# Routing stage: a batch's turn, logits, counts and places at other points of the next batch

## What was changed

On TensorE, with P0 to P5 for the six projections of batch b, the order was P0 P1 P2 turn(b-1) P3 logits(b-1) P4 P5 counts(b-1). It becomes P0 P1 turn P2 logits P3 counts P4 P5. On VectorE `choose(b-1)` follows the add of tile 2 where it followed that of tile 3, and `place(b-1)` follows the add of tile 3, ahead of the adds of tiles 4 and 5 and of `norm(b)`; before it followed `norm(b)`. What follows the last batch is unchanged.

```diff
-        TURN_AT, LOGITS_AT = 2, 3
+        TURN_AT, LOGITS_AT, COUNTS_AT = 1, 2, 3
...
                         if not first(b) and t == LOGITS_AT:
                             logits(b - 1)
-                    if not first(b):
-                        counts(b - 1)
+                        if not first(b) and t == COUNTS_AT:
+                            counts(b - 1)
...
                         add(b, q, t)
                         if not first(b) and t == LOGITS_AT:
                             choose(b - 1)
+                        if not first(b) and t == COUNTS_AT:
+                            place(b - 1, 1 - q)
                     norm(b, q)
-                    if not first(b):
-                        place(b - 1, 1 - q)
```

## What the kernel has to compute

```python
h = h + _L0_attn_ref(_layernorm(h), Wq, Wk, Wv, Wo)    # h: 8 batches x 768 tokens x 256
xf = _layernorm(h).reshape(-1, 256)
logits = xf @ Wr + br                                  # 8 experts
topk_w, topk_idx = jax.lax.top_k(logits, 2)
topk_w = jax.nn.softmax(topk_w, axis=-1)
gate = jnp.sum(jax.nn.one_hot(topk_idx, 8) * topk_w[..., None], axis=1)
hh = jax.nn.relu(jnp.einsum('th,ehf->etf', xf, W1) + b1[:, None, :])
y = jnp.einsum('etf,efh->eth', hh, W2) + b2[:, None, :]
out = jnp.einsum('te,eth->th', gate, y)
h = h + out
```

## The kernel as it stood

| | before |
|---|---|
| median of the runs | 2365.11 us |
| the profiled execution's own time | 2366.71 us |
| its span in the trace | 2364.9 us |
| TensorE (PE) busy, share of the span | 2061.5 us, 87% |
| VectorE (DVE) busy | 1784.2 us, 75% |
| ScalarE (ACT) busy | 1073.1 us, 45% |
| GpSimd (POOL) busy | 883.2 us, 37% |
| first scatter to last scatter of the routing stage | 1682.5 to 1896.6 us |

### Its profile

The page is one execution under the profiler, slowest core; times in us unless marked ns, Lnnn a source line. Parts: engine busy times, 40 slices in busy tenths (PEclk is TensorE's granted clock), DMA queues, the critical chain, the costliest instruction groups (busy, mean ns, idle before and its releaser), DMA issues. The chain is left out here.

```text
span 2364.9 us, 58768 instructions
## 1 busy us (share of the span) xinstructions
PE 2061.5 (87%) x21124; PEld 1243.0 (53%) x21125; DVE 1784.2 (75%) x3243; ACT 1073.1 (45%) x2468; POOL 883.2 (37%) x841
## 2 busy tenths in 40 slices
PE   0369999999999999999999999886999469999990
PEld 0234444444444444444444444334877459999990
DVE  8679999999999999999999999971444524444442
ACT  2045556656656655665655665640111124444430
POOL 1015525534534544444454352300233524444440
PEclk6689999999999999999999999997989679999995
DMA  5234455345445444544543544426766269888878
GB/s 156 59 92 112 112 126 128 112 117 122 127 105 122 125 116 116 134 115 105 146 115 94 143 109 117 126 56 214 241 199 230 83 184 213 212 212 210 211 177 324
DMA packets 194707, 343.87 MB, mean 145 GB/s; under 512 B 48576, under 2 KB 127936, under 8 KB 194496
## 3 DMA queue, kind: packets, MB, share of 16 engines
q1 hardware_dynamic: 159936, 289.18, 44.4%
q0 software_dynamic: 20736, 32.91, 7.1%
q10 hardware_dynamic: 13824, 18.88, 2.2%
HBM read 228.00 MB, written 105.02 MB: 141 GB/s over the span
## 5 line engine op out<-in xcount | busy, mean ns | idle before, releaser
L712 ACT ACTIVATE a_prob<-ps_s,a_nmax 128x768 f32<-128x768 f32 x768 | 685.7, 897 | 580.0 <-DVE a_nmax L799 580.0
L799 DVE TENSOR_REDUCE a_nmax<-ps_s 128x1 f32<-128x768 f32 x768 | 694.6, 943 | 49.6 <-PE ps_s L643 44.4
L805 DVE STREAM_TRANSPOSE a_probT<-a_prob 128x768 f32<-128x768 f32 x768 | 700.2, 950 | 1.5 <-PE ps_o L650 1.5
L643 PE MATMUL ps_s<-a_kT,a_qT 64*128 64x384 f32 x3072 | 615.9, 515 | 54.5 <-ACT a_prob L712 50.3
L650 PE MATMUL ps_o<-a_probT,a_vrep 32*64 32x384 f32 x12288 | 560.8, 491 | 6.4 <-DVE a_probT L805 4.5
L643 PEld LDWEIGHTS ps_s<-a_kT,a_qT 64*128 64x128 f32 x3072 | 260.3, 186 | 391.4 <-ACT a_prob L712 274.6
L775 POOL TENSOR_TENSOR a_o<-a_o,a_invrow 128x1536 f32<-128x1536 f32 x32 | 110.0, 3438 | 791.5 <-ACT a_o L720 791.5
L650 PEld LDWEIGHTS ps_o<-a_probT,a_vrep 32*64 32x64 f32 x12288 | 243.6, 132 | 293.6 <-issue 129.8
L469 POOL TENSOR_TENSOR a_prod<-a_raw,a_table 128x384 f32<-128x384 f32 x304 | 294.1, 1002 | 29.1 <-DVE a_qp L474 22.1
L1347 POOL DMA_INDIRECT acc_d<-e_y,e_row_i x104 | 161.6, 1554 | 249.0 <-DVE e_y L1367 245.8
L978 PE MATMUL ps_ra<-wo,r_oT 128*128 128x256 f32 x768 | 190.4, 405 | 33.8 <-DMA r_oT<-oT_d 23.2
(11 more groups left out here) (210 smaller groups left out, 1307.2 us busy)
## 6 DMA issues: line engine op xcount, KB each, us to landing
e_w<-in_L_ffn_W_dram SPq DMA_DIRECT2D x104, 512.0 KB
a_qT<-q_d SPq DMA_DIRECT2D x124, 384.0 KB, 9.1
a_vrep<-v_d SPq DMA_DIRECT2D x128, 192.0 KB, 3.9
a_invrow<-inv_d SPq DMA_DIRECT2D x64, 384.0 KB, 5.3
oT_d<-a_o SPq DMA_DIRECT2D x32, 768.0 KB, 3.2
r_oT<-oT_d SPq DMA_DIRECT2D x64, 384.0 KB, 6.3
q_d<-a_qp SPq DMA_DIRECT2D x31, 768.0 KB, 3.9
e_x<-xs_d SPq DMA_DIRECT2D x104, 132.0 KB
```

The costliest lines, as they stand in the source:

```text
L643: last = pe.matmul(S[:, s % 2, r, 0:HALF], qT[rows, par, 2 * hp + c, P * t:P * t + P], kT[rows, par, :], start=True, stop=True)
L712: act.activation(prob[:, s % RING, :].rearrange("p (r k) -> p r k", r=2), S[:, s % 2, :, 0:HALF], ACT.Exp, bias=nmax[:, s % RING:s % RING ...
L799: v.tensor_reduce(nmax[:, s % RING:s % RING + 1], S[:, s % 2, :, 0:HALF], AX.XY, ALU.max, negate=True).then_inc(max_ready, 1)
L805: v.transpose(turned(par, s), prob[:, s % RING, :]).then_inc(t_ready, 1)
```

## Measured

Run time went up by 0.89%.

The changed kernel took 2384.82 us (median, 2375.97 to 2390.05) against 2364.25 us before: a ratio of 1.0089, 95% interval 1.0071 to 1.0106. It is 20.6 us slower. The ratio is of the means of the fast runs; one run of the kernel before, of 2590.85 us, is not among them.

The account below looks back on a forecast made before the run. TensorE was taken to set the pace in the routing stage; 4 us (mask wait) + 3.4 us (last scatters) = 7.4 us, with 1 us counted for the stall, gave a forecast of 2357 us, a gain of 8 us, range 2343 to 2368 us.

Parts of the forecast that it names:

- The counts' wait for the mask goes, 4 us: TensorE's counts matmul waited 6.9 us for VectorE's mask; with a whole projection between logits and counts, 4 us should go.
- The last batch's scatters no longer wait, 3.4 us: At the stage's end, GpSimd's last scatters start some 8 us sooner, so their 3.4 us wait for the previous batch goes.
- The turn, behind two projections only, keeps 1.9 us of slack, and the places fit in: On TensorE 1.9 of 5.2 us slack remain after the normalised rows; VectorE's 3.2 us place fits beside two projections, 7 us.
- An unexplained stall, which holds VectorE for 7.74 us, may shrink a little, 1 us: Mid-batch stall ahead of the logits' bias may shrink as scatters spread into quieter time; counted as 1 us in all.
- The way to the other side that was named: Stall delays place and normalisation; TensorE waits about 2 us more in each of seven batches, +14 us, 2379 us.

## Looking back

### Why the prediction missed

Measured: the change made the kernel 20.6 us slower (ratio 1.0089, interval 1.0071 to 1.0106); forecast was a gain of 8 us, 2357 us, with a range of 2343 to 2368 us.

**The main cause.** Placing the tokens ahead of the normalisation starts GpSimd's 12 indirect scatters of a batch earlier within the batch. These scatters go with a disturbance of the other engines, a window: from some 12 to 15 us after the first of them TensorE often starts only one matmul per 0.7 to 1.4 us, and signals of TensorE that are due reach VectorE and ScalarE only about 17 us after that first scatter (in one batch each: 17.18 us in the kernel before, 17.14 in the changed one, 17.22 and 17.42 with either half of the change). Before, this window lay on the last two projections, with the logits already done. After the change it lies between the turn and the logits. With the new order on TensorE kept and only the places put back behind the normalisation, the kernel took 2360.7 us (ratio 0.9994). With the places ahead and turn and logits in their old spots it took 2388.3 us (1.0105). With the scatters replaced by plain transfers, the kernels before and after took 2324.0 and 2326.5 us, so without scatters the change costs 2.5 us at most of its 20.6. The loss is the window, met at another point of the batch.

**How it costs.** On TensorE, from the groups by line of the routing stage: the logits' matmuls went from 24.5 to 39.5 us busy (+15.0), since TensorE, mostly idle in the window, came out of it at a granted clock of 0.50 instead of 1.00; the waits for ScalarE's copies, which themselves wait for the turn's late signal, went from 0.7 to 8.2 us (+7.5); the projections' gaps grew from 10.0 to 14.2 us (+4.2) and their busy time by 2.0 us. Against it stand 4.2 us less of waiting for the mask. That adds up to 24.5 us; the busy times of neighbouring groups overlap in part, and by start times the last choice of experts comes 21.0 us later (1891.42 against 1870.45 us). The stage's tail, from that choice to the first load of the next stage, is 5.2 us shorter (37.8 us before, 32.6 after), which leaves the 15.8 us at that load. Not all of the low clock is new: in the kernel before it read 0.50 from 1786 to 1788 us too, behind the logits. New is that the logits themselves run on it.

**Step by step.** *The counts' wait for the mask goes, 4 us*: right, 6.9 became 2.7 us. *The last batch's scatters no longer wait, 3.4 us*: right in kind, 3.4 us between slot numbers and first scatter became 0.8, a gain of 2.6 us. *The turn, behind two projections only, keeps 1.9 us of slack, and the places fit in*: right enough, its wait for the normalised rows was 5.2 us in all and is 5.7, though the slack was 0.9 us in the batch read (rows ready at 1780.14 us, turn at 1781.04 us). *An unexplained stall, which holds VectorE for 7.74 us, may shrink a little, 1 us*: this is the step that failed. In place of a gain of 1 us the stall brought the 20.6 us of loss. It was in the trace, in six of the eight choices of experts, and it was priced by hope instead of being tied to something. The kernel before has what ties it, the first scatter, the turn and VectorE's release in two batches:

```profile
1712.55 0.96 POOL L967 DMA_INDIRECT xs_d<-r_xn,r_idx  x1 [14.99 <-DVE r_idx L1143]
1714.97 1.47 PE L986 MATMUL ps_rx<-ident,r_xn 128*128 128x128 f32 x12
1729.74 0.21 DVE L1104 TENSOR_TENSOR r_lg<-ps_rl,br 128x48 f32<-128x48 f32 x1 [4.22 <-remote]
...
1745.07 0.96 POOL L967 DMA_INDIRECT xs_d<-r_xn,r_idx  x1 [17.65 <-DVE r_idx L1143]
1746.33 1.47 PE L986 MATMUL ps_rx<-ident,r_xn 128*128 128x128 f32 x12
1762.25 0.21 DVE L1104 TENSOR_TENSOR r_lg<-ps_rl,br 128x48 f32<-128x48 f32 x1 [7.74 <-remote]
```

From the first scatter it is 17.19 and 17.18 us to the release, from the turn 14.77 and 15.92 us. The batch behind them (scatter 1774.87, turn 1776.15, release 1792.02 us) gives 17.15 and 15.87 us; with it and its neighbour alone the turn would have looked as good an anchor as the scatter. The change moves the scatters; so the stall moves with them, and one has to ask on what it lands.

The way to the other side that was named (the stall delays places and normalisation, and the turn waits, 2379 us) had the stall as its source and was near in size by luck, since its path was another: the turn did not wait longer. What waited were the logits, and what they lost most by was the clock.

**Reading TensorE's ends.** The changed kernel's record has the turn end at 1782.51 us and ScalarE start on it at 1788.88 us. The Trainium skill ("Perfetto Trace Analysis", section "Summary: the profiler window per engine type") says that TensorE's recorded end is an estimate and that the signal's way is not in the record. The trace agrees that the recorded end is not when the others may start: 6.4 us lie between. The trace does not tell whether the signal or the work itself was late.

**Instruction fetch as another reading.** The Trainium skill ("Runtime: NRT & Kernel Launch", section "Instruction fetch mechanics") says that a taken branch out of the fetched code stalls an engine until a DMA has brought the code. If that were the window, it would stand at the loop's jump. In these traces it ends some 17 us behind the first scatter wherever that is in the code, also beside the last batch's projections, which are outside the loop (first scatter at 1840.31 us, ScalarE released at 1857.40 us), and is gone without the scatters. The trace shows no stall at the jump: the four projections around the border of two batches took 14.04 or 14.05 us each time. Nor does it show code being fetched: the changed kernel's record has no packet on the instruction queues from 1700 to 1858 us, a stretch with five such windows.

**What stays open.** Why indirect scatters do this: the list of indices, the scattered rows in DRAM, the pace of issue or GpSimd's loop. Traffic alone does not: with plain transfers the DMA engines moved up to 398 GB/s as well, with no window. Also open is why some signals come late well before 17 us: VectorE was released as "remote" 8.7 us after the first scatter in two batches of the kernel before and 12.2 us after it in a third. All runs were profiled; whether the window stands without the profiler was not tried.

### What to carry to other kernels

An unexplained stall that recurs in every iteration is to be tied to an event before anything is moved: take the distance from each candidate's start to the release in several iterations, such as differ from each other, and the one that stays constant (here 17.1 to 17.2 us from the first indirect scatter in six batches, against 14.8 to 16.1 us from the turn) is the candidate to test by taking it away. Then lay the stall over the new order. Here, on projections with the logits done, a batch took 29.4 us against 25.4 us without scatters; between the turn and the logits, a short chain in which each waits for the one before, it took 33.3 us against 26.0 us. Moving a producer earlier can cost more than the wait that it saves.

### What the runs showed of the hardware

- A batch of 12 indirect scatters by GpSimd (0.96 us each, one every 1.26 us) is followed by late signals of TensorE. The last of a batch's late releases came 16.9 to 17.6 us after its first issue in four kernels, in the changed one (1788.9 us) 2.2 us after the last issue had ended; others came 7.0 to 8.9 us after the first issue, and a few at 12.2 to 16.6 us. The release does not follow the landing of the rows: in the changed kernel the scatters' queue still moved 0.27 MB from 1789 to 1791 us, behind the release, and in the kernel before its last packets were over at 1790.7 us, 1.3 us ahead of the release at 1792.02 us.
- The same bytes in 12 plain transfers from the same queue took 6.37 us to issue and left no such wait, and the kernel became 1.7% faster than before (ratio 0.9833, two runs, rows unsorted).
- 24 logits' matmuls took 2.74 us at a granted clock of 1.00 and 5.24 us at 0.50.
